# Reordering the expert matmuls of the last two units of a transformer-and-experts kernel

**Trace summary.** The page is one execution under the profiler, slowest core; times in us unless marked ns, Lnnn a source line. Parts: engine busy times, 40 slices in busy tenths (PEclk is TensorE's granted clock), DMA queues, the critical chain, the costliest instruction groups (busy, mean ns, idle before and its releaser), DMA issues.

```text
span 245.4 us, 4539 instructions
## 1 busy us (share of the span) xinstructions
PE 221.4 (90%) x1781; PEld 183.4 (75%) x1781; DVE 168.6 (69%) x350; ACT 137.7 (56%) x292; POOL 42.0 (17%) x33
## 2 busy tenths in 40 slices
PE   2998877899988986999999999999999997989995
PEld 2478744336864864789699878969988996979994
DVE  1586979866679789798918899893279895610122
ACT  2046800772392254487967668795888844584520
POOL 8520057700410000400003140000335000000000
PEclk9999999999999999899999999999999999999999
DMA  6941772170000000000000000000000000000000
GB/s 158 362 187 30 206 201 80 41 304 0 5 1 3 0 0 4 0 1 4 0 3 0 0 4 23 3 0 3 0 1 25 0 0 3 0 23 3 0 3 21
DMA packets 6959, 10.44 MB, mean 43 GB/s; under 512 B 850, under 2 KB 6170, under 8 KB 6682
## 3 DMA queue, kind: packets, MB, share of 16 engines
q1 hardware_dynamic: 6938, 10.15, 13.0%
HBM read 6.43 MB, written 0.52 MB: 28 GB/s over the span
## 4 chain that ended last, share of the span: by engine, by line
PE 55%; DVE 31%; issue 3%; ACT 3%; SPq 3%; DMA 2%; POOL 2%; DVEq 0%; ACTq 0%; POOLq 0%
PE PB L614 20%; DVE nmax L1073 10%; PE PB L508 4%; PE PB L594 4%; PE PB L498 4%; DVE weighted L1158 3%; PE PB L596 3%; PE PB L595 3%; PE PB L480 3%; DVE weighted L1145 3%; SPq L288 3%; DVE early L1119 2%; DVE early L220 2%; POOL early L220 2%; PE PB L413 1%
## 5 line engine op out<-in xcount | busy, mean ns | idle before, releaser
L915 ACT ACTIVATE hT<-PB,early_in 128x256 f32<-128x256 f32 x128 | 50.9, 474 | 29.4 <-PE PB L596 29.1
L614 PE MATMUL PB<-w,hT 128*128 128x128 f32 x512 | 65.1, 277 | 0.4 <-DVE xT L1225 0.4
L614 PEld LDWEIGHTS PB<-w,hT 128*128 128x128 f32 x512 | 60.9, 192 | 2.1 <-issue 0.4
L1073 DVE TENSOR_REDUCE nmax<-PB 128x1 f32<-128x512 f32 x64 | 40.3, 684 | 14.7 <-PE PB L480 14.3
L594 PE MATMUL PB<-x2h,w1h 128*128 128x256 f32 x128 | 40.9, 320 | 2.6 <-ACT hT L915 1.3
L847 ACT ACTIVATE pT<-PB 128x512 f32<-128x512 f32 x64 | 34.7, 594 | 14.9 <-PE PB L498 14.7
L595 PE MATMUL PB<-x2l,w1h 128*128 128x256 f32 x128 | 36.0, 281 | 0.0
L596 PE MATMUL PB<-x2h,w1l 128*128 128x256 f32 x128 | 35.9, 281 | 0.0
L1225 DVE SCALAR_TENSOR_TENSOR xT<-PB,comb,xT 128x128 f32<-128x128 f32 x48 | 14.6, 346 | 25.7 <-PE PB L614 25.3
L594 PEld LDWEIGHTS PB<-x2h,w1h 128*128 128x128 f32 x128 | 24.5, 191 | 6.3 <-ACT hT L915 4.1
L435 PE MATMUL PB<-ones 128*128 128x128 f32 x170 | 25.4, 278 | 0.9 <-DVE parts L1034 0.9
(11 more groups left out here) (146 smaller groups left out, 286.3 us busy)
## 6 DMA issues: line engine op xcount, KB each, us to landing
pT<-in_w SPq DMA_DIRECT2D x1, 2048.0 KB, 10.4
w<-in_w SPq DMA_DIRECT2D x1, 2048.0 KB
hT<-parts SPq DMA_DIRECT2D x12, 128.0 KB, 2.5
qst<-parts SPq DMA_DIRECT2D x6, 128.0 KB, 2.4
kst<-parts SPq DMA_DIRECT2D x6, 128.0 KB, 2.4
late_in<-in_late SPq DMA_DIRECT2D x1, 718.0 KB, 7.1
pT<-in_cut SPq DMA_DIRECT2D x3, 192.0 KB, 6.5
xT<-in_xT SPq DMA_DIRECT2D x2, 256.0 KB, 4.4
```

What stands on the lines that cost most here:

```text
L614: last = mm(PB[:, OUTB[e], t * P:(t + 1) * P], hT[:, k % RING, f, t * P:(t + 1) * P], w2[:, e, f, :], start=(f == 0), stop=(f == FT - 1))
L915: go(hT[:, k % RING, f, :], PB[:, HIDB + f // 2, (f % 2) * UT:(f % 2 + 1) * UT], ACT.Gelu_apprx_tanh, bias=early_in[:, EARLY["b1"]][:, e * ...
L1073: v_.tensor_reduce(nmax[:, u, i, h:h + 1], max_psum(u, h, i), AX.X, ALU.max, negate=True).then_inc(s["smax_red"], 1)
```

**Timings so far.**

- time, median of 3: 247.32 us
- profiled execution, time / span: 247.24 us / 245.4 us
- TensorE matmuls busy: 221.4 us (90%)
- VectorE busy: 168.6 us (69%)
- ScalarE busy: 137.7 us (56%)
- GpSimd busy: 42.0 us (17%)
- mean granted TensorE clock: 0.993

**Task.**

```python
x = x + _L0_ffn_ref(_L0_cond_ref(x, cond_512, ...), ...)   # x: (2, 512, 128) float32
x = x + _L1_ffn_ref(_L1_cond_ref(x, cond_512, ...), ...)

def _L1_cond_ref(x, s, ...):                 # mixing of the 16 heads within each token
    kx = modulated_linear(x, s, k_aff_w, k_aff_b, k_w, k_b).reshape(B, N, 16, 8)
    scores = jnp.einsum('bnhd,bnjd->bnhj', kx, kx) / math.sqrt(D)
    out = jnp.einsum('bnhj,bnjd->bnhd', jax.nn.softmax(scores, axis=-1), kx).reshape(B, N, F)
    return modulated_linear(out, s, o_aff_w, o_aff_b, o_w, o_b)

def _L1_ffn_ref(x, Wg, bg, W1, b1, W2, b2):  # 8 experts, weights of the best 2
    gate_scores = jax.nn.softmax(x @ Wg + bg, axis=-1)
    topk_scores, topk_idx = jax.lax.top_k(gate_scores, 2)
    topk_scores = topk_scores / (jnp.sum(topk_scores, axis=-1, keepdims=True) + 1e-08)
    combine_w = jnp.einsum('bsk,bske->bse', topk_scores, jax.nn.one_hot(topk_idx, 8))
    for e in range(8):
        h = jax.nn.gelu(x @ W1[e] + b1[e])   # 128 -> 512
        output = output + (h @ W2[e] + b2[e]) * combine_w[..., e:e + 1]   # 512 -> 128
```

**Change tried.** In units 2 and 3 TensorE runs the first layer one to two experts ahead of the second one, instead of four first layers at the start. The second layers use four output banks in turn (7, 1, 3, 4) instead of two, with waits to match. `combine_rows` comes after the first tile of expert 1's second layer, `start_output` after that of expert 2. In unit 2 `mix_back`, `mix_out` and `gate_scores` of unit 3 stand around the second layer of expert 6. VectorE's adds stand elsewhere in its program: in unit 2 the add of expert 0 comes between `mix_scores` and `mix_sums`, 1 and 2 after the two `mix_values`, 3 to 5 after `mix_normalise`. On ScalarE `x2_high` is only split off `mix_out`.

```diff
--- before.py
+++ after.py
@@ -260,6 +260,10 @@
 
             return MAXB if u >= 2 and g else SMALL
 
+        def out_bank(u, e):
+
+            return OUTB[e] if adds_on_pool(u) else (OUTB[0], OUTB[1], PROBB + 1, SMALL)[e % RING]
+
         def max_psum(u, h, i):
 
             n = (u * H0 + h) * TU + i
@@ -608,10 +612,15 @@
                 k = u * E + e
                 if t == 0:
                     pe.wait_ge(s["gelu_ok"], (k + 1) * FT)
-                    if k >= 2:
-                        free_output(k - 2)
+                    if adds_on_pool(u) or (e < 2 and u < U - 1):
+                        if k >= 2:
+                            free_output(k - 2)
+                    elif u == U - 1 or e >= RING:
+                        free_output(k - RING)
+                    elif e == RING - 1:
+                        pe.wait_ge(s["K2_ok"], U)
                 for f in range(FT):
-                    last = mm(PB[:, OUTB[e], t * P:(t + 1) * P], hT[:, k % RING, f, t * P:(t + 1) * P], w2[:, e, f, :],
+                    last = mm(PB[:, out_bank(u, e), t * P:(t + 1) * P], hT[:, k % RING, f, t * P:(t + 1) * P], w2[:, e, f, :],
                               start=(f == 0), stop=(f == FT - 1))
                 if t == TU - 1:
                     last.then_inc(s["y2_ps"], 1)
@@ -702,7 +711,7 @@
                     pe.wait_ge(s["glog_ok"], u + 1)
                     pe.wait_ge(s["smax_red"], ((U - 1) * H0 + GROUP) * TU)
                     free_output(u * E - 3)
-                for e in range(RING):
+                for e in range(RING if v is not None else 0):
                     for p in range(2):
                         up(u, e, (p,))
                         i = 2 * e + p
@@ -779,28 +788,33 @@
                         max_scores(v + 1, 3)
                     down(u, RING + 3, 1)
                 else:
+                    up(u, 0)
+                    up(u, 1)
                     down(u, 0, 0)
                     down(u, 0, 1)
-                    up(u, RING)
+                    up(u, 2)
                     down(u, 1, 0)
+                    if u < U - 1:
+                        free_output(u * E - 1)
+                    combine_rows(u)
                     down(u, 1, 1)
-                    pe.wait_ge(s["init_ok"], u + 1)
-                    up(u, RING + 1)
-                    for p in range(2 * TU):
-                        down(u, 2 + p // TU, p % TU)
-                        if p == TU - 1:
-                            up(u, RING + 2)
-                    up(u, RING + 3)
-                    if c is not None:
-                        mix_back(c)
-                    for e in range(RING, E):
+                    up(u, 3)
+                    down(u, 2, 0)
+                    start_output(u)
+                    down(u, 2, 1)
+                    for e in range(3, E):
+                        if e + 1 < E - 1:
+                            up(u, e + 1)
+                        if e == E - 2 and c is not None:
+                            mix_back(c)
                         down(u, e, 0)
+                        if e + 1 == E - 2:
+                            up(u, E - 1)
+                        if e == E - 2 and c is not None:
+                            mix_out(c)
                         down(u, e, 1)
-                        if c is not None:
-                            if e == RING:
-                                mix_out(c)
-                            if e == RING + 1:
-                                gate_scores(c)
+                        if e == E - 2 and c is not None:
+                            gate_scores(c)
 
         @block.scalar
         def _(act):
@@ -873,6 +887,8 @@
             def mix_out(u):
                 act.wait_ge(s["x2_ps"], u + 1)
                 go(x2T, PB[:, mix_bank(u), 0:UT], ACT.Identity, bias=vec[:, V_OB1:V_OB1 + 1], scale=dem[:, 2, u // HALVES:u // HALVES + 1]).then_inc(s["x2_ok"], 1)
+
+            def x2_high(u):
                 if u:
                     act.wait_ge(s["h_ps"], u * E * 2)
                 act.wait_ge(s["x2_ok"], u + 1)
@@ -902,7 +918,7 @@
                 act.wait_ge(s["y2_ps"], k + 1)
                 act.wait_ge(s["acc_ok"], (k - 1) * TU)
                 for t in range(TU):
-                    last = go(scaled_out[:, e % 2, t, :], PB[:, OUTB[e], t * P:(t + 1) * P], ACT.Copy, scale=comb[:, u % 2, t, e:e + 1])
+                    last = go(scaled_out[:, e % 2, t, :], PB[:, out_bank(u, e), t * P:(t + 1) * P], ACT.Copy, scale=comb[:, u % 2, t, e:e + 1])
                 last.then_inc(s["scaled_ok"], 1)
 
             def gelus(u, e):
@@ -947,6 +963,7 @@
             mix_back(0)
             spread_reciprocals(1)
             mix_out(0)
+            x2_high(0)
             gate_exp(0)
             load_table(ACT.Gelu_apprx_tanh)
             for u in range(U):
@@ -979,6 +996,7 @@
                     mix_back(c)
                     spread_reciprocals(v)
                     mix_out(c)
+                    x2_high(c)
                     scale_output(u, RING + 1)
                 else:
                     for e in range(RING, E):
@@ -1222,7 +1241,7 @@
                 if k:
                     dve.wait_ge(s["acc_ok"], k * TU)
                 for t in range(TU):
-                    v_.scalar_tensor_tensor(acc[:, u % 2, (e + 1) % 2, t, :], PB[:, OUTB[e], t * P:(t + 1) * P], comb[:, u % 2, t, e:e + 1],
+                    v_.scalar_tensor_tensor(acc[:, u % 2, (e + 1) % 2, t, :], PB[:, out_bank(u, e), t * P:(t + 1) * P], comb[:, u % 2, t, e:e + 1],
                                             acc[:, u % 2, e % 2, t, :], ALU.mult, ALU.add).then_inc(s["acc_ok"], 1)
 
             second_weights()
@@ -1315,26 +1334,24 @@
                     if c is not None:
                         key_sums(c)
                         mix_scores(c)
+                        add_expert(u, 0)
                         mix_sums(c)
                         mix_values(c, 0)
-                    add_expert(u, 0)
-                    add_expert(u, 1)
-                    if c is not None:
+                        add_expert(u, 1)
                         mix_values(c, 1)
+                        add_expert(u, 2)
                         mix_value_sums(c)
                         mix_normalise(c)
-                    add_expert(u, 2)
-                    add_expert(u, 3)
-                    add_expert(u, RING)
-                    if c is not None:
+                        for e in range(3, RING + 2):
+                            add_expert(u, e)
                         split_x2(c)
-                    add_expert(u, RING + 1)
-                    if c is not None:
                         gate_logits(c)
-                    add_expert(u, RING + 2)
-                    if c is not None:
+                        add_expert(u, RING + 2)
                         gating(c)
-                    add_expert(u, RING + 3)
+                        add_expert(u, RING + 3)
+                    else:
+                        for e in range(E):
+                            add_expert(u, e)
 
 
 def lay_out(a):
```

**Outcome.** The changed kernel takes 245.68 us (median of 19 runs, 243.9 to 246.74), the kernel before 248.21 us in the same runs (246.1 to 249.31). The gain is not one of the clock: at a mean granted TensorE clock of 1.00 the changed kernel took 243.9 and 244.33 us and the kernel before, run beside the experiments, 246.19 to 246.43 us; at 0.986 the medians are 246.3 and 248.4 us. The profiled execution has a span of 244.3 us and a mean granted TensorE clock of 0.986, against 0.993 before.

A forecast was written before the change was run, and what follows sets the result against it. TensorE was taken to bound both units, except for first layers waiting for Gelus and unit 2's wait for VectorE's mixing. Gains of 1.9 us in unit 2 and 0.8 in unit 3, together 2.7, gave 244.6 us, range 243.3 to 246.2.

The forecast's parts named there:

- Faster, by about 2.7 us: Whole kernel: units 2 and 3 together gain 2.7 us, giving 244.6 us; chance of faster by over 0.5% 0.86.
- The mixing ends later, and the gain is in the shorter tail: Unit 2: VectorE's mixing for unit 3 ends at 206.4, 2.2 us later, but less TensorE work is left behind it.
- Unit 2 gains 1.9 us: End of unit 2: unit 3 starts at about 211.2 instead of 213.1, 1.9 us gained.
- the stretch behind the mixing: TensorE, end of unit 2: only two second layers (3.56 us) and 1.2 us of small matmuls are left after the mixing.
- the wait for the copy: VectorE in unit 2: free at 191.4, but add 0 waits for the start of the output, put at 193.7.
- Unit 3 gains 0.8 us: Opening of unit 3: 1.8 us lost by first layers waiting for Gelus becomes 1.0, 0.8 us gained.
- the late return of the Gelu table: Start of unit 3: the table returns just after the first layer needs it, a little of the 1.0 us lost.
- The strongest way to the other side: VectorE's order in unit 2: output start at 197, not 193.7, slides mixing 3.3 us; unit 3 starts 214.5, time about 248 us.

**Why the prediction was right, and which terms were mis-sized.**

**The main cause.** The change makes the kernel faster by 2.3 us (ratio 0.9908, interval 0.9884 to 0.9932). In the traces 1.13 us come from unit 2 and 0.87 us from unit 3. With the new order in unit 2 alone the kernel gained 1.2 us (ratio 0.9952), with it in unit 3 alone 0.9 us (0.9964). In unit 2 the cause is what TensorE has left to do once VectorE's mixing for unit 3 is ready: two second layers of 1.78 us and not four, so that unit 3 starts 4.72 us after the mixing instead of 8.68. Putting one second layer back behind the mixing, with the same work in all, gave back the whole gain (ratio 1.0009): unit 3 then started 3.27 us later behind the mixing, 1.78 us for the layer and about 1.5 us for a lower clock behind a longer wait, and in the one execution at full clock the kernel was 1.6 us slower than the changed one. In unit 3 the cause is the opening: two first layers in a row, which lose 0.95 us, instead of four, which lost 1.85 us in waiting for the Gelus that free their two banks.

**Faster, by about 2.7 us: held.** The prediction said 244.6 us (243.3 to 246.2); measured were 245.68 us. Part of the distance is the base: it reckoned from 247.32 us, and over 19 runs the kernel before has 248.21. By differences, taking the gain from the ratio, 2.7 us were forecast and 2.3 measured.

**The mixing ends later, and the gain is in the shorter tail: held.** It said that the mixing would be ready 2.2 us later than before and that unit 3 would still start sooner. It was ready 2.83 us later, 26.77 us after unit 2 began instead of 23.94, and the tail became 3.96 us shorter.

**Unit 2 gains 1.9 us: too much, 1.13 measured.** The way was right, and the stretch behind the mixing came as forecast (4.72 us for 4.76), but two other terms were mis-sized. The first is the exponential's table load on ScalarE, 1.28 us. Before, it ran at 189.73 while VectorE was still working on the scores, and cost nothing. After the change ScalarE's program reaches it only behind the copy of the output's start, at 194.24, when VectorE's scores have been ready since 192.3. VectorE's sums then waited 1.33 us for the exponential, after the 1.95 us that the add of expert 0 had waited for that copy. The prediction had the wait for the copy and not the one for the table; the copy's end came 0.4 us sooner than it forecast (13.0 us after unit 2's start instead of 13.4), which hid a part. In all the mixing was ready 26.77 us after unit 2's start and not the forecast 26.1, 0.6 us late. (The forecast's own terms behind the copy add up to 206.5 us and not the stated 206.4, a rounding.) The load also held up the Gelus behind it: TensorE came to the mixing transposes 25.3 us after unit 2's start, not 24.7 as forecast, and 24.8 with the table loaded sooner. With the table loaded ahead of the copy and nothing else changed, the time fell to 244.46 us (ratio 0.984), unit 2 was 1.43 us shorter, and the wait for the exponential was gone. The Trainium skill, in "ScalarE: Activation LUTs", section "What ACT_TABLE_LOAD costs", measures about 1283 ns for the load, and the trace agrees with its 1.28 us. The page adds about 1380 ns of drain to every switch; the trace has the load begin 0.02 us after the copy's end and the exponential 1.30 us after the load's start (194.24 to 195.54), so no such drain stands in this chain, and the measurement decides. The second term is a fault of reading: the start of unit 3 before the change was taken from the chain (213.13), that of unit 2 from the timeline (180.27). In the timeline unit 3 starts at 212.89, so 0.24 us of the 1.9 were never there. The 0.6 and the 0.24 us together are, to rounding, the 0.8 us that unit 2 fell short.

**Unit 3 gains 0.8 us: held, 0.87 measured.** One detail of it did not: it expected the late return of the Gelu table to cost a little at unit 3's start. The first Gelu began 1.34 us after the first `up` (212.67 to 214.01), against 1.32 us before the change, so against the kernel before that cost was nothing. With the exponential's table loaded sooner it began after 1.15 us and unit 3 took 28.41 us, so up to 0.2 us may still lie there.

**The strongest way to the other side: did not come.** It said that a start of the output 3.3 us later than forecast would slide the mixing by as much and bring the time to about 248 us. The start came in time. That what stands ahead of VectorE's sums does slide the mixing is seen at the table load: with it out of the way the mixing was ready 1.43 us sooner and unit 3 started 1.43 us sooner.

**What else could have brought the gain.** The order without the banks loses: with two output banks the second layers waited 4.4 us for adds, 3.2 us of it in unit 2, where the adds stand between and behind the pieces of the mixing, and the kernel took 250.21 us (ratio 1.0106). The banks without the order bring no gain that shows: ratio 0.9993 (0.9957 to 1.0028), where the 0.4 us of waits for adds were gone and the wait for the mixing was 1.9 instead of 1.4 us. Four banks let TensorE run ahead of adds that are held up by the mixing, and only the order turns that into an earlier start of unit 3.

**What stays open.** After the change TensorE still waits 1.5 us for the mixing, and 0.6 us with the table loaded sooner. Whether add 0 could leave the mixing chain as well was not tried. The kernel with the new order and two banks also makes its start of the output one tile earlier, and no run separates the two; its mixing was ready 25.9 us after unit 2's start, sooner than the changed kernel's, so this is not what made it slower.

**What to carry to other kernels.**

Where one engine waits for another's chain, reckon the next stage's start as the chain's end plus the work that stands behind the meeting point in program order, and put as much of the independent work as the buffers allow ahead of that point: here a chain 2.83 us longer was worth it for a tail 3.96 us shorter. When an instruction moves behind another in a chain, look also at what its engine does right before it, such as a table load that used to run in idle time: moved ahead of the copy, the load gave back 1.43 us. Take all marks of a sum from one view of the profile.

**What the hardware showed that was not expected.**

TensorE's clock: in the kernel with the mixing's matmuls one expert sooner TensorE stood still for 2.73 us ahead of the mixing transposes. The granted clock was then 0.50, the lower of its two levels (1.2 GHz), from 207 us to past 210 us, and then back at 1.00 (2.4 GHz). After a wait of 1.5 us at the same place in the changed kernel it stayed at 1.00. The length of the wait alone does not decide it. A wait of 1.88 us with the four banks alone was followed by some 3 us at 0.50, and so was one of 1.21 us with the new order and two banks (192.77, where 16 matmuls took 3.52 us). A second wait of 1.21 us in that same kernel (227.48) was not: 16 matmuls took 2.02 us. The eight matmuls behind the transposes took 1.91 us with the mixing's matmuls one expert sooner and 1.06 in the changed kernel, and about 1.5 us of the first one's loss came from it, almost as much as from the second layer that was moved (1.78 us). The Trainium skill says in "TensorE: Matmul & The Clock Gate", section "Part 1: The HAM clock gate", that the gate goes by how busy the engine has been and has only these two rates; the traces agree in that each of these falls came behind a wait and no third level shows.

The spread of the times goes with this clock: the kernel before took 246.2 to 246.8 us in executions with a mean granted clock of 0.998 or more and 248.7 to 249.8 us in those at 0.979.

With the exponential's table loaded sooner, a copy ran on ScalarE under that table without a load of its own (193.67, behind the load at 192.25). "ScalarE: Activation LUTs" of the Trainium skill says in its section on table sets that cheap functions such as copy are in every set, and this row agrees.
